# Top-2 by sort and replace, shared down products in one block, and weight splits moved in time, in a macaron block on one core

### What is the reference?

```python
# macaron: x += 0.5*ffn(ln(x)); x += attn(ln(x)); x += 0.5*ffn(ln(x))
def ffn(x):                       # H=256, I=176, E=8 experts, TOPK=2
    flat = x.reshape(-1, H)
    shared_out = sigmoid(flat @ shared_gate.T) * (flat @ shared_up.T) @ shared_down.T
    weights = softmax(flat @ router_w.T)
    top_w, top_idx = top_k(weights, 2)
    comb = zeros_like(weights).at[arange(N)[:, None], top_idx].add(top_w)
    he = sigmoid(einsum('nh,eih->nei', bf16(flat), w_gate)) * einsum('nh,eih->nei', bf16(flat), w_up)
    de = einsum('nei,ehi->neh', he, w_down)                       # bf16
    routed = (bf16(comb)[:, :, None] * de).sum(axis=1)
    return x + shared_out + routed
def attn(x):                      # layer norm, time shift, one wkv step, Wo; layer norm, channel mix
    h = ln(x); k, v, r = mix_k(h) @ Wk.T, mix_v(h) @ Wv.T, mix_r(h) @ Wr.T
    x = x + sigmoid(r) * wkv(k, v) @ Wo.T
    h = ln(x); return x + sigmoid(mix_cr(h) @ Wcr.T) * (silu(mix_ck(h) @ Wkey.T) @ Wval.T)
```

### What does the change do?

- Top-2: in place of the pairwise comparison of 8 x 8 weights with a table for ties, `max` sorts the 8 weights of each token, all but the first two are overwritten by -1, `match_replace` puts 0 where the two are found (6 columns of filler stand behind each row), and the routing weight is the weight less the rest.
- The shared products of a down pass are made for all four tiles first (`down_shared`), over all 128 rows.
- Value weights arrive in a buffer of their own, key weights in X2. The k/v weights arrive first, value weights last. Their rounding and splits stand elsewhere in the lists of ScalarE and GpSimd; GpSimd first waits for the routing weights of pass 0.
- All shared inner low halves are made by GpSimd.
- The spread of the routing weights stands later in passes 0 and 2, behind the next norm's transposes, and for even passes it goes to an output bank (`bank[5]`). The norm of block 1 stands earlier.

```diff
+FILL = 6
+        val_stage = sb("val_stage", [P, MC * H])
+        weight_row = sb("weight_row", [P, B, T, E + FILL])
+        weight = weight_row[:, :, :, 0:E]
+        top = sb("top", [P, T, E])
+        rest = sb("rest", [P, T, E + FILL])
-        key_stage = mixed[:, 0:2, :, :].rearrange("p a k s -> p (a k s)")
-        val_stage = mixed[:, 1:3, :, :].rearrange("p a k s -> p (a k s)")
+        key_stage = X2[:].rearrange("p b t h -> p (b t h)")
+        SPREAD = (OUT + 1, TR + 1)
...
             sp.wait_ge(gu_loaded[1], 16)
+            sp.dma_start(kv_stage, rkv_d[:, 1:3].rearrange("p w k m -> p (w k m)")).then_inc(kv_loaded, 16)
+            sp.wait_ge(down_loaded, 16)
             sp.dma_start(key_stage, key_d).then_inc(key_loaded, 16)
-            sp.wait_ge(down_loaded, 16)
-            sp.wait_ge(key_w_lo_ready, 4)
-            sp.dma_start(val_stage, val_d).then_inc(val_loaded, 16)
...
             sp.dma_start(cr_w[:, :, :], cr_d).then_inc(cr_loaded, 16)
+            sp.dma_start(val_stage[:, :], val_d).then_inc(val_loaded, 16)
...
GpSimd
             inv_std(1)
+            pool.wait_ge(comb_ready, 1)
             pool.wait_ge(shared_down_hi_ready, 1)
             g.tensor_tensor(shared_down_lo[:].rearrange("p s h -> p (s h)"), shared_down,
...
-            split_key_weights()
+            split_shared(0, 0)
+            split_kv_weights()
+            split_shared(0, 1)
+            split_key_weights(0)
+            split_shared(1, 0)
+            split_key_weights(1)
+            split_shared(1, 1)
+            split_key_weights(2)
+            split_key_weights(3)
+            inv_std(2)
+            r_over_b(0)
             split_value_weights()
-            for s in range(2):
-                split_shared(1, s)
-            inv_std(2)
-            split_kv_weights()
-            r_over_b(0)
             inv_std(3)
...
             inv_std(7, [1])
+            split_shared(3, 0)
+            split_shared(3, 1)
ScalarE
             round_shared(0, 0)
-            round_key_weights(0)
             expert(0, 4)
-            for n in range(1, 4):
-                round_key_weights(n)
+            norm_tile(1, X, 1)
             shared(0, 1)
+            norm_tile(1, X, 3)
             expert(0, 5)
-            copy_comb(0)
-            norm_tile(1, X, 1)
-            norm_tile(1, X, 3)
+            act.wait_ge(kv_loaded, 16)
+            for w in range(2):
+                a(kv_hi[:, w].rearrange("p k m -> p (k m)"), kv_stage[:, w * KH * H:(w + 1) * KH * H],
+                  ACT.Copy).then_inc(kv_w_hi_ready, 1)
             expert(0, 6)
+            round_shared(0, 1)
             copy_hi(1, 0)
...
-            half_residual(0, (0, 1))
+            copy_comb(0)
             expert(0, 9)
             copy_bf(1, 1)
-            half_residual(0, (2, 3))
+            round_key_weights(0)
             shared(1, 0)
             expert(0, 10)
             round_shared(1, 0)
+            round_key_weights(1)
...
             round_shared(1, 1)
-            act.wait_ge(val_loaded, 16)
-            a(val_hi[:].rearrange("p m h -> p (m h)"), val_stage, ACT.Copy).then_inc(val_hi_ready, 1)
...
+            round_key_weights(2)
+            round_key_weights(3)
+            half_residual(0)
             copy_comb(1)
...
             experts(1, 4, 7)
+            act.wait_ge(val_loaded, 16)
+            a(val_hi[:].rearrange("p m h -> p (m h)"), val_stage[:, :], ACT.Copy).then_inc(val_hi_ready, 1)
             round_kv_in(0, 0)
VectorE
                     if part == 5:
-                        v.tensor_tensor(pair[:, :, :, :], w.unsqueeze(2).broadcast_to([P, T, E, E]),
-                                        w.unsqueeze(3).broadcast_to([P, T, E, E]), ALU.subtract).then_inc(soft_step, 1)
+                        for t in range(T):
+                            last = v.max(top[:, t, :], w[:, t, :])
+                        last.then_inc(soft_step, 1)
                     if part == 6:
-                        v.tensor_tensor(beats[:, :, :, :], pair[:, :, :, :],
-                                        tie[:, :, :].unsqueeze(1).broadcast_to([P, T, E, E]),
-                                        ALU.is_ge).then_inc(soft_step, 1)
+                        v.memset(top[:, :, TOPK:E], -1.0).then_inc(soft_step, 1)
                     if part == 7:
-                        v.tensor_reduce(rank[:, :, :], beats[:, :, :, :], AX.X, ALU.add).then_inc(soft_step, 1)
+                        for t in range(T):
+                            last = v.match_replace(rest[:, t, :], top[:, t, :], weight_row[:, b, t, :], 0.0)
+                        last.then_inc(soft_step, 1)
...
+                        v.tensor_tensor(comb[:, :, :, :], w.unsqueeze(3).broadcast_to([P, T, E, RUN]),
+                                        rest[:, :, 0:E].unsqueeze(3).broadcast_to([P, T, E, RUN]), ALU.subtract).then_inc(comb_ready, 1)
...
             expert(0, 3)
+            norm(1, X)
             combine_weights(0, 0, 4)
TensorE
+            def down_shared(j):
...
+                terms = [(shared_main_hi[b], shared_down_hi[:, 1, :]), (shared_main_hi[b], shared_down_lo[:, 1, :]),
+                         (shared_main_lo[b], shared_down_hi[:, 1, :]),
+                         (shared_tail[b], shared_down_hi[:, 0, :]), (shared_tail[b], shared_down_lo[:, 0, :])]
+                for t in range(T):
+                    for n, (x, w) in enumerate(terms):
+                        mm(tok(OUT, t), x[:, t * P:(t + 1) * P], w, start=(t % 2 == 0 and n == 0), stop=False,
+                           skip_group_check=True)
...
-            expert(0, 5)
+            experts(0, 5, 7)
+            transpose_ln(1)
+            experts(0, 7, 9)
             pe.wait_ge(consts_ready, 4)
             spread_comb(0)
-            expert(0, 6)
-            transpose_ln(1)
-            experts(0, 7, 10)
+            expert(0, 9)
...
             shared(1, 1)
+            down_shared(0)
             down(0, 0)
...
-            experts(2, 0, 3)
+            experts(2, 0, 6)
+            transpose_ln(7)
+            experts(2, 6, 7)
             spread_comb(2)
-            experts(2, 3, 6)
-            transpose_ln(7)
-            experts(2, 6, 10)
+            experts(2, 7, 10)
...
             experts(3, 0, EC)
+            down_shared(3)
             down(3, 0)
             down(3, 1)
```

More of the change, by code:

```diff
@@ L58 @@
 ACT_NORMS = {1: (1, 3), 2: (1, 3), 6: (1, 3), 7: (1, 3)}
-TINY = 1.1754944e-38
+FILL = 6
 G1, B1, G2, B2, FIRST, MIX_R, MIX_K, MIX_V, CMIX_K, CMIX_R = range(10)
@@ L122, in macaron_kernel @@
 def macaron_kernel(nc, x_d, expert_gu_d, expert_down_d, shared_gu_d, shared_down_d,
-                   rkv_d, wo_d, cr_d, key_d, val_d, vec_d, ident_d, tie_d, out_d):
+                   rkv_d, wo_d, cr_d, key_d, val_d, vec_d, ident_d, out_d):
     f32, f32r, bf16 = mybir.dt.float32, mybir.dt.float32r, mybir.dt.bfloat16
@@ L155, in macaron_kernel @@
         ident_bf = sb("ident_bf", [P, P], bf16)
-        tie = sb("tie", [P, E, E])
         minus_half = sb("minus_half", [P, T])
@@ L185, in macaron_kernel @@
         sig_neg = sb("sig_neg", [P, B, T, E])
-        weight = sb("weight", [P, B, T, E])
+        weight_row = sb("weight_row", [P, B, T, E + FILL])
+        weight = weight_row[:, :, :, 0:E]
         row_sum = sb("row_sum", [P, B, T])
         row_inv = sb("row_inv", [P, B, T])
-        pair = sb("pair", [P, T, E, E])
-        beats = sb("beats", [P, T, E, E])
-        rank = sb("rank", [P, T, E])
+        top = sb("top", [P, T, E])
+        rest = sb("rest", [P, T, E + FILL])
         comb = sb("comb", [P, T, E, RUN], bf16)
@@ L247, in macaron_kernel @@
         ident_loaded = sem("ident_loaded")
-        tie_loaded = sem("tie_loaded")
         vec_loaded = sem("vec_loaded")
@@ L347, in _ @@
             sp.wait_ge(gu_loaded[1], 16)
+            sp.dma_start(kv_stage, rkv_d[:, 1:3].rearrange("p w k m -> p (w k m)")).then_inc(kv_loaded, 16)
+            sp.wait_ge(down_loaded, 16)
             sp.dma_start(key_stage, key_d).then_inc(key_loaded, 16)
-            sp.wait_ge(down_loaded, 16)
-            sp.wait_ge(key_w_lo_ready, 4)
-            sp.dma_start(val_stage, val_d).then_inc(val_loaded, 16)
-            sp.dma_start(kv_stage, rkv_d[:, 1:3].rearrange("p w k m -> p (w k m)")).then_inc(kv_loaded, 16)
             sp.dma_start(r_w[:, :, :], rkv_d[:, 0]).then_inc(r_loaded, 16)
@@ L395, in residual_scalars, with split_key_weights @@
                                     ALU.mult).then_inc(residual_scale_ready, 1)
-            def split_key_weights():
+            def split_key_weights(n):
                 kh, kl = (w[:, :, :].rearrange("p k m -> p (k m)") for w in (key_hi, key_lo))
[L399 to L403, removed]
+                cols = slice(n * S, (n + 1) * S)
+                pool.wait_ge(key_w_hi_ready, n + 1)
+                g.tensor_tensor(kl[:, cols], key_stage[:, cols], kh[:, cols].bitcast(f32),
+                                ALU.subtract).then_inc(key_w_lo_ready, 1)
```

(60 more changed lines are left out.)

### What does the profiler show before the change?

One profiled execution on the slowest core, in us unless ns is written; L12 is line 12 of the kernel. 1 busy time (PEld: TensorE's weight loads), 2 busy tenths in 40 slices (PEclk: granted clock), 3 DMA queues, 4 the chain that ended last, 5 costly groups with the idle time before them and its releaser, 6 DMA issues.

```text
span 216.1 us, 3044 instructions
## 1 busy us (share of the span) xinstructions
PE 191.4 (89%) x1023; PEld 133.4 (62%) x1030; DVE 169.5 (78%) x336; ACT 119.3 (55%) x213; POOL 59.3 (27%) x89
## 2 busy tenths in 40 slices
PE   7589197997789989999999999999998699999993
PEld 2245153783435658888757798898984245873572
DVE  3689966998699998969987899576869977958921
ACT  2569169851658960345497454347954597328400
POOL 3829500079800402143004020445026800000000
PEclk9999859999699999999999999999999999999999
DMA  6997290000000000000000000000000000011002
GB/s 180 287 299 164 44 390 5 3 0 0 5 0 0 0 0 5 0 0 0 0 3 0 0 0 3 0 2 5 0 0 0 0 0 3 0 49 49 3 26 72
DMA packets 4479, 8.62 MB, mean 40 GB/s; under 512 B 624, under 2 KB 2800, under 8 KB 4208
## 3 DMA queue, kind: packets, MB, share of 16 engines
q1 hardware_dynamic: 3312, 6.16, 7.9%
q0 software_dynamic: 720, 2.16, 5.2%
q10 hardware_dynamic: 432, 0.11, 0.2%
HBM read 9.55 MB, written 1.05 MB: 49 GB/s over the span
## 4 chain that ended last, share of the span: by engine, by line
PE 51%; issue 16%; DVE 14%; POOL 8%; ACT 7%; DMA 1%; DVEq 0%; POOLq 0%; ACTq 0%
PE bank L1293 13%; PE bank L1304 7%; PE bank L1345 7%; PE bank L1421 7%; PE bank L1341 4%; PE bank L1378 3%; PE bank L1363 3%; PE bank L1390 3%; DVE inner L901 3%; POOL val_lo L410 3%; PE bank L1265 2%; POOL key_lo L402 2%; DVE silu_lo L1043 1%; DMA X<-in_x 1%; ACT sig_bf L580 1%
## 5 line engine op out<-in xcount | busy, mean ns | idle before, releaser
L1304 PE MATMUL bank<-actT_bf,expert_gu 128*128 128x512 bf16 x169 | 44.6, 399 | 7.1 <-DVE inner L901 3.1
L901 DVE TENSOR_TENSOR inner<-sig_bf,bank 128x512 bf16<-128x512 bf16 x44 | 29.5, 683 | 10.4 <-ACT sig_bf L580 8.8
L1304 PEld LDWEIGHTS bank<-actT_bf,expert_gu 128*128 128x128 bf16 x176 | 15.8, 102 | 32.0 <-DVE inner L901 10.7
L580 ACT ACTIVATE sig_bf<-bank 128x512 bf16<-128x512 f32 x44 | 25.9, 595 | 12.5 <-PE bank L1304 9.4
L1345 PE MATMUL bank<-expert_down,inner 128*128 128x256 bf16 x176 | 22.3, 274 | 0.4 <-DVE inner L924 0.4
L373 POOL TENSOR_TENSOR rstd<-var_eps,minus_half 128x2 f32<-128x2 f32 x16 | 12.0, 748 | 37.5 <-DVE var_eps L824 28.4
L1345 PEld LDWEIGHTS bank<-expert_down,inner 128*128 128x128 bf16 x176 | 15.7, 98 | 4.6 <-DVE inner L924 0.9
L1421 PE MATMUL bank<-val_hi,silu_hi 128*128 128x256 f32 x64 | 18.2, 284 | 0.0
L1421 PE MATMUL bank<-val_lo,silu_hi 128*128 128x256 f32 x64 | 17.9, 280 | 0.0
L1421 PE MATMUL bank<-val_hi,silu_lo 128*128 128x256 f32 x64 | 17.9, 280 | 0.0
L1034 DVE TENSOR_TENSOR inner<-inner,bank 128x512 f32<-128x512 f32 x16 | 10.4, 683 | 7.2 <-ACT inner L654 7.2
(11 more groups left out here) (136 smaller groups left out, 443.3 us busy)
## 6 DMA issues: line engine op xcount, KB each, us to landing
expert_gu<-in_expert_gu POOLq DMA_DIRECT2D x3, 384.0 KB, 7.2
mixed<-in_key SPq DMA_DIRECT2D x1, 1024.0 KB, 8.1
mixed<-in_val SPq DMA_DIRECT2D x1, 1024.0 KB, 4.9
result<-X SPq DMA_DIRECT2D x4, 256.0 KB, 2.1
expert_down<-in_expert_down POOLq DMA_DIRECT2D x1, 704.0 KB, 11.4
X<-in_x SPq DMA_DIRECT2D x2, 256.0 KB, 3.3
X<-in_x SPq DMA_DIRECT2D x1, 512.0 KB, 8.2
ww_rel<-in_rkv SPq DMA_DIRECT2D x1, 512.0 KB, 6.7
```

The costliest lines, as they stand in the source:

```text
L580: a(sig_bf[:, n % 2, :], ring_bank(n, 0)[:, :], ACT.Sigmoid).then_inc(act_read_ring, 1)
L901: v.tensor_tensor(inner[:, c, :], sig_bf[:, n % 2, :], ring_bank(n, 1)[:, :], ALU.mult).then_inc(dve_read_ring, 1)
L1304: last = mm(ring_bank(n, side)[:, :], expert_gu[:, c, side, k, :], actT_bf[:, j % 2, k, :], start=(k == 0), stop=(k == KH - 1))
```

### How long did it take before?

| | |
|---|---|
| median of 3 runs | 218.04 us |
| profiled execution | 217.91 us, its span 216.1 us |
| granted clock of TensorE, mean | 0.976 |
| busy | TensorE 191.4 (89%), VectorE 169.5 (78%), ScalarE 119.3 (55%), GpSimd 59.3 (27%) |
| chain that ended last | PE 51%, issue 16%, DVE 14%, POOL 8%, ACT 7% |
| pair subtraction (L881), four passes | 2.7 us, 674 ns each |

### Did it help?

The edit saved 4.9% of the run time.

The changed kernel takes 206.8 us (median of 4 runs, 205.79 to 208.87) where the kernel before takes 217.99 us: the ratio is 0.9509, 95% interval 0.9462 to 0.9556. The profiled execution took 206.84 us, its span is 205.0 us (216.1 before), and the mean granted clock is 0.992 (0.976 before).

A forecast was written before the change was run, and what follows sets the result against it. TensorE is busy 89% of the span, so time is won only where it idles or runs at the lower clock. 218.0 - 3 - 1.3 - 3 - 0.3 - 2.4 - 1.5 + 1.5 = 208.0 us, range 204.5 to 212.5.

The forecast's parts named there:

- the sort: Top-2 ranking on VectorE: four max and four replace instructions for three wide operations, worth 0.3 us over all passes.
- the first stall: TensorE idles 4.95 us before spreading pass 0's routing weights while VectorE ranks beside GpSimd's key split; 3 us gain claimed.
- the second stall: GpSimd's value split (5.68 us) and two shared splits stand ahead of the next norm's inverse deviations; moving the value split: 3 us.
- the shared products: Down passes: shared part run in one block, 0.6 us per tile, 2.4 us over twelve tiles, plus 1.5 us in the tail.
- the two terms: Pass 0's wait for routing weights: 3 us of TensorE's idle time and 1.3 us for the lower clock behind it.
- The step that let TensorE go on to the next transposes: TensorE's list: next transposes go before the spread of the routing weights; counted within the 3 us, no size of its own.
- the tail: Last pass: the shared block fills the wait for the last weighted chunks, gaining 1.5 us.
- Losses: 1.5 us lost: value-weight rounding inside ScalarE's attention stage, and GpSimd's later splits slowing VectorE's work in SBUF.
- its way to the other side: Small max and replace instructions and GpSimd's longer queue cost two or three us each per pass: 221 us; slower chance 0.02.

### Why was the prediction right in its time, and which terms were off?

The forecast was 208.0 us, in a range of 204.5 to 212.5; measured were 206.8 us. The main cause of the gain is GpSimd's schedule: its weight splits no longer run beside VectorE's ranking in pass 0, and its value split no longer stands ahead of the third norm, whose transposes TensorE waits for. The kernel before with nothing but a wait that keeps GpSimd idle during that ranking took 215.16 us in place of 218.78 us; the kernel after with only the value split and its rounding put back took 210.52 us in place of 206.8 (2.1 us more by the ratios to the kernel before measured beside each, 3.7 by the medians). The third part is the shared down products in one block (2.9 us when undone), and the fourth the sort (2.7 us when undone). The forecast came out near by terms that missed both ways: between the two timelines, the stage of the first stall gave 6.9 us where 4.3 were forecast and the second stall 3.5 where 3 were forecast; the shared products gave 2.7 where 3.9 were forecast, and 1.9 us were lost where 1.5 were forecast.

- **First stall (TensorE waits for the routing weights of pass 0), forecast 3 us and 1.3 us for the clock.** The mechanism was right. With GpSimd idle in the kernel before, the pair subtraction took 0.42 us in place of 1.42, TensorE's idle time fell from 4.95 to 1.89 us, and the granted clock between 28 and 36 us went from 0.74 to 1.00: 3.6 us by the medians, 3.9 by the spans, and 4.3 up to the logits of pass 1, the 4.3 that the two terms make. The same stage gained more in the full change, 6.9 us in spite of 0.95 us lost at the start. As a forecast of the full change the term was too small: it did not count that the second norm is made ahead of the ranking and that ScalarE's half residual and VectorE's splits leave this stage. That this is the rest is argued from the traces; no run isolates it. The step that let TensorE go on to the next transposes before it spreads the routing weights was no gain of its own: with the spread of pass 0 alone put back the kernel took 207.49 us in place of 206.8, a difference inside the uncertainty, since the bank that TensorE needs next comes free just after the weights are ready.
- **Why it was contention.** With GpSimd splitting beside them, operations of two SBUF tensors went from 0.42 to 1.42 and from 0.2 to 0.98 us, while the reduction of 128x32 stayed at 0.19 and the four sorts at 0.37 us. Of those with one input, a cast of 128x128 went from 0.22 to 1.10 us and two normalizations of 128x256 (`TENSOR_SCALAR`) from 0.73 to 1.69 us. Four extra subtractions put onto GpSimd during the ranking of the new kernel took it from 206.8 to 210.42 us. The Trainium skill, "SBUF — State Buffer", section "Who interferes with whom", has VectorE's second read port shared with GpSimd, so that a VectorE instruction with two SBUF inputs contends with a GpSimd instruction that reads SBUF; one with at most one SBUF input does not, unless it runs in a mode that uses both ports, as casts and operations with a scalar can. The durations above agree with it.
- **Second stall (GpSimd's value split stands ahead of the third norm), forecast 3 us.** Right in mechanism and nearly in size: 3.5 us between the experts of pass 1 and the r products, and 2.1 to 3.7 us when the value work was put back. Part of it is the clock: behind the stall the matmuls of four experts took 4.56 us in the kernel before and 3.88 us after it.
- **The sort, forecast 0.3 us.** This step failed. With the pairwise ranking put back the kernel took 209.46 us, 2.7 us more (2.0 us between the profiled spans, 0.3 of it from the start). The forecast weighed eight small instructions against three wide ones, 0.3 us over all passes; with GpSimd idle they are indeed nearly alike, 1.25 and 1.44 us in a pass. It overlooked where GpSimd's work went: key splits now stand beside the ranking of pass 1, and there the pair steps take 1.42 and 1.37 us, while sort and replace, of one input each, are not slowed. The forecast did have GpSimd's later splits slow VectorE, but only among its losses. The rest of the price is the clock behind the longer wait, 0.79 in place of 1.00 between 44 and 52 us.
- **The shared products in one block, forecast 2.4 us over three passes and 1.5 us in the tail.** The tail gave 1.75 us and pass 2 gave 1.2 us, which is 0.3 us a tile where 0.2 were forecast. Undoing the block cost 2.9 us by the medians and 3.8 by the traces from equal starts, near the 3.9 forecast. But against the kernel before, only one of the three passes gained: pass 0 took 9.29 us against 8.99, as TensorE idles 1.46 us there for the routing weights of pass 1, whose last step takes 1.67 us beside GpSimd's splits, and in pass 1 TensorE idles 1.29 us behind the down products. The forecast counted the gain in all twelve tiles. A half-height product started 0.21 us after its neighbour and the next 0.31 us after it, where full-height ones are 0.12 us apart. The Trainium skill, "TensorEngine Tiling (Array Packing)", section "Key Properties", says that a change of tiling mode drains TensorE; these gaps agree with it.
- **Losses, forecast 1.5 us.** 1.9 us between the r products of block 0 and the down products of pass 2; 0.5 us of them in the stage with the rounding of the value weights, 0.35 us in the down block of pass 1, 0.6 to 0.8 us in pass 2, where ScalarE's copies stand in another order. These are read off the traces, not tried. A slower kernel was not near: the small max and replace instructions, which the forecast named as its way to the other side, are the faster form beside GpSimd.

### What carries over to other kernels?

Before changing an operation that looks slow, compare its duration where GpSimd is idle and where it is busy: a row of 1.42 us for what takes 0.42 us elsewhere is a matter of GpSimd's schedule, and one wait may give what a rewrite would. When work is moved off one stage, look up what it will stand beside in the next; in these traces reductions, sorts and replaces kept their time beside GpSimd, while operations of two SBUF tensors, the cast and the normalization did not, so look at the row of each before it is left there. And price a stall of TensorE with the slower clock behind it, not by its idle time alone.

### What was not expected of the hardware?

- Even tiny operations of VectorE can lose nearly the time of a GpSimd instruction, 1.0 us each in that trace: the multiplication of 128x32 values took 0.98 us beside GpSimd, 0.19 to 0.20 us alone. The cast of 128x128 took 1.10 us beside it (0.33 us in the kernel before) and 0.22 us alone.
- Sorts and replaces are cheap: four `MAX8` of 8 values in 0.37 us, four pairs of load and replace in 0.66 us, beside GpSimd or not.
- In the profiled execution of the kernel after, the granted clock was 0.57 between 10 and 14 us, with TensorE busy for 3.92 of the 4 us, which cost 0.95 us up to the logits of pass 0; the kernel before had 1.00 there. Over the four runs of the kernel after the mean clock went from 0.984 to 1.000 and the time from 208.87 to 205.79 us. The variant with the shared products in each tile had 0.996 to 1.000 in all four. What decides over this dip was not tried.

```profile
10.00:14.00 4.00, 3.92 (x11) 2.05 (x12) 2.53 (x4) 2.52 (x5) 0.30 (x1) 0.57 1.03 245
```
